# First task of the towers: S1 and S2 summed in the last chunk, six low parts made by GpSimd in place of VectorE, and a last fold with a summed identity

## The chip, the cores and the metric

One NeuronCore of a Trainium2 chip runs one launch of the kernel. The time is device microseconds of one execution. TensorE is PE in the profile (its weight loads PEld), VectorE is DVE, ScalarE is ACT, GpSimd is POOL, and the queue of SyncE that issues the transfers is SPq.

## The reference, cut to what matters

```
x (2048,1024)  We (8,1024,1024)  Wg (4,8,1024)  Wt1 (4,512,1024)  Wt2 (4,512)
expert_out = relu(einsum('bd,ehd->bhe', x, We))
gate       = softmax(einsum('bd,ted->bet', x, Wg), axis=1)
gated      = einsum('bhe,bet->bht', expert_out, gate)
h1         = relu(einsum('bht,tkh->bkt', gated, Wt1))
out        = einsum('bkt,tk->bt', h1, Wt2)
```

All of it is float32.

## The kernel before

**Numbers in two parts.** Each float32 operand of TensorE is split: ScalarE copies it to fp32r (the high part, `right_highs` and `left_highs`, lines 729 and 775), and a subtraction gives what is left over (the low part). A product of a 128x128 stationary block and 512 columns is then three matmuls for each of four k blocks: high by high (L980), high by low (L982), low by high (L984). So one product is 12 matmuls, and PE cannot start it before the low parts are there.

**Two stages.** The experts take 32 steps (four chunks of 512 rows, eight steps each). Then come the towers: four tasks, each of a first unit (`first_unit`: four right operands of gated blocks, numbered 0 to 3, 16 products) and a second unit (`second_unit`: a Winograd scheme of seven right operands W11, W21, T1, T2, T3, W22, T4 against seven left operands A11, A12, S1, S2, S3, S4, A22, two products each, in this order). T1 to T4 are sums of gated blocks (`tower_weight_sum`, L1300), S1 to S4 are sums of the blocks of Wt1 (`x_sum`, L1213). S1 needs A21 and A22; S2 = A11 - S1; S4 = A12 + S2; S3 = A21 - A11. S4 is written over A12, S3 over S1, so they wait until the low parts of those are made. A gated block comes from DRAM, is turned by a transpose on VectorE (`turn`, L1284), gets its high part on ScalarE and its low part (two pieces of 128x1024) on GpSimd (`right_lows`, L638), except operand 3 and W22, which VectorE does in one instruction (`tower_lows`, L1306). All low parts of left operands of the towers are VectorE's (`left_lows`, L1218, 128x1024 each).

**What sets the order.** Each engine's list is written out by hand, in order, and semaphores tie the lists. Four things matter here:

- VectorE's list in the first unit of task 0: turn 3; low A22; sums S1, S2; low 3; low S1; two heads of C11; turns of W11 and T1; sum T1; turn W21; two heads of C21 and a reduction; sum S4; lows S2, S4; sum S3; turn W22; sums T2, T3; two heads of C12; low S3; two heads of C22 and a reduction. A head (L1323, L1326) multiplies a finished bank with Wt2 and adds it up; PE may open the bank again only after that. The second unit begins with sum T4, two turns for the next task, and `add_c11` (L1246).
- ScalarE's list in the second unit (lines of `copy_p1`, `copy_p5`, `copy_v`): after the copies of product 0 it has high T3, high A11 of the next task, the two relus that wait for `add_c11`, high W22, high A12, `copy_p5` twice, and then `copy_v`. PE's fifth product of that unit (T3) waits for `copy_v` (the terms of L794).
- SyncE's queue: W21 is loaded into the place of operand 3 and so waits for that one's low part; W22 and the next task's operands 1 and 2 stand behind it in the queue.
- GpSimd's list: lows of 0, 1, 2, W11, W21, T1, T2, T3, T4, then 0 of the next task. Before operand 0 it makes a 128x128 identity (`unit_matrix`).

The last chunk's steps 4 to 6 have no sums on VectorE; chunks 1 and 2 have sums S1, S2, S3 there, for the next chunk. In the last step ScalarE makes the highs of A11, A12, A21 and A22 of task 0; those of S1 and S2 stand at the head of the first unit. At the end `fold_results` adds up groups of 32 partitions: for each of four column blocks of the identity and each of two result tiles one matmul (128 by 32 stationary, 128 columns, float32), eight in all.

Of the kernel before, what the change touches and what calls it, by code (L numbers as in the profile page):

```python
# [55 lines left out]
LEFT_ORDER = ((A21, A12, A22, S1, S2, S4, S3), (A11, A12, S1, A22, S2, S3, S4)) + (tuple(range(7)),) * 2  # L56
LOW_BY_POOL = ((S3,), (A22, S2, S3), (A22, S4), (A22, S4))
TOWER_LEFT_ORDER = (A11, A12, A21, A22, S1, S2, S4, S3)
LOW_BY_DVE = ((A21, A12, A22, S1, S2, S4), (A11, A12, S1, S4)) + ((A11, A12, S1, S2, S3),) * 2


def mmoe_kernel(nc, x, we, wg, wt1, wt2, out):
# [25 lines left out]
    with ExitStack() as ctx:  # L88
# [34 lines left out]
        unit_matrix = expd[:, :, :].rearrange("p g e -> p (g e)")  # L123
        HALF_RESULTS = TASKS // 2 * CHUNKS * ROW_BLOCKS
# [57 lines left out]
        unit_made = sem("unit_made")  # L182
        unit_turned = sem("unit_turned")
# [66 lines left out]
        def low_on_dve(m):  # L250
            if m >= EXPERT_RIGHTS:
                return (m - EXPERT_RIGHTS) % TOWER_RIGHTS in (3, QUARTERS + W22)
            if m < FIRST:
                return False
            S, j = step_of(m)
            return j == W22 and (S < STEPS - 1 or S > STEPS and 0 < S % STEPS < STEPS - 1)
# [37 lines left out]
        for c in range(SETS):  # L294
            for j in LEFT_ORDER[c] if c < CHUNKS else TOWER_LEFT_ORDER:
                lefts[c, j] = len(lefts) + 1

        def low_counts(by, c, j):
            if c >= CHUNKS:
                return (sum(len(some) for some in by) + (c - CHUNKS) * len(TOWER_LEFT_ORDER)  # L300
                        + TOWER_LEFT_ORDER.index(j) + 1)
            return sum(len(by[d]) for d in range(c)) + by[c].index(j) + 1
# [73 lines left out]
        def wait_left_low(engine, c, j):  # L376
            if c >= CHUNKS or j in LOW_BY_DVE[c]:
                engine.wait_ge(left_low_made, low_counts(LOW_BY_DVE, c, j))
            else:
                engine.wait_ge(left_low_by_pool, low_counts(LOW_BY_POOL, c, j))  # L380

# [240 lines left out]
        def _(pool):  # L622
# [63 lines left out]
            for m in range(operand(STEPS, T1), RIGHTS):  # L686
                S = step_of(m)[0]
                if m == EXPERT_RIGHTS:
                    pool.wait_ge(chain, CHUNKS * 4)
                    nc.gpsimd.memset(unit_matrix, 0.0).then_inc(unit_zero, 1)  # L690
                    pool.wait_ge(unit_zero, 1)
                    nc.gpsimd.affine_select(out=unit_matrix, in_=unit_matrix, compare_op=ALU.not_equal, fill=1.0,
                                            base=0, pattern=[[-1, P]], channel_multiplier=1).then_inc(unit_made, 1)
                if m < EXPERT_RIGHTS and S % STEPS == 0:
                    if m == operand(S, T2):
                        left_lows(S // STEPS, A22)
                        if S == STEPS:
                            left_lows(1, S2)
                            left_lows(1, S3)
                    if m == operand(S, T3) and S > STEPS:  # L700
                        left_lows(S // STEPS, S4)
                if not low_on_dve(m):
                    right_lows(m)
                if m == operand(STEPS, T4):
                    add_to_first_spare(T2)
                if m == operand(STEPS + 1, T4):
                    add_to_first_spare(T4)

        @block.scalar
        def _(act):  # L710
# [85 lines left out]
            def next_left(S, j):  # L796
                if S == ALL_STEPS - 1:
                    if j in (A11, A12, S3, A22):
                        left_highs(CHUNKS, A21 if j == S3 else j)
                elif S % STEPS == STEPS - 1:  # L800
                    left_highs(S // STEPS + 1, j)
# [113 lines left out]
            for t in range(TASKS):  # L915
# [4 lines left out]
                left_highs(L, S1)  # L920
                left_highs(L, S2)
                if t:
                    right_highs(tower_right(t, 3))
# [51 lines left out]
        def _(pe):  # L975
# [164 lines left out]
            def fold_results():  # L1140
                pe.wait_ge(unit_made, 1)
                pe.wait_ge(unit_reduced, TASKS * CHUNKS)
                for q in range(P // B):
                    for n in range(2):
                        last = nc.tensor.matmul(bank_a[n][0:B, 0:HALF_RESULTS], unit_matrix[:, q * B:(q + 1) * B],
                                                results[n], start=q == 0, stop=q == P // B - 1)
# [11 lines left out]
        def _(dve):  # L1158
# [181 lines left out]

            def first_unit(t):
                S, L, banks = unit(t, 0), CHUNKS + t, unit_banks(t)
                if t == 0:
                    turn(t, 3)
                left_lows(L, A22)
                x_sum(L, S1)
                x_sum(L, S2)
                if t == 0:
                    tower_lows(t, 3)
                left_lows(L, S1)  # L1350
                if t:
# [3 lines left out]
                if t:  # L1355
                    tower_lows(t, 3)
                turn(t, QUARTERS + W11)
# [8 lines left out]
                x_sum(L, S4)  # L1366
                left_lows(L, S2)
                left_lows(L, S4)
                x_sum(L, S3)
# [5 lines left out]
                left_lows(L, S3)  # L1375
# [47 lines left out]
            def expert_step(S):  # L1423
# [16 lines left out]
                if 0 < c < CHUNKS - 1 and s in (4, 5, 6):  # L1440
# [108 lines left out]
```

## Time and profile before

| what | value |
|---|---|
| median of 3 runs | 1622.18 us (1622.12 to 1623.09) |
| profiled execution | 1621.45 us, its span 1619.7 us |
| PE busy | 1588.7 us (98% of the span) |
| DVE, ACT, POOL busy | 1341.0, 870.2, 1192.8 us |
| granted clock of TensorE, mean | 0.995 |

The profiled execution lies 0.7 us below the median. Its span is the stretch from the first to the last instruction, and 1.75 us lie around it. A busy PE means that matmuls overlap; a stretch in which PE is busy for less than its length has a stall in it.

### The profile page before, as it was taken

The numbers are of one execution on the slowest core, as the hardware profiler recorded it, in microseconds if no ns is written. First come the engines' busy times: TensorE is split into PE (matmuls) and PEld (weight loads), VectorE is DVE, ScalarE is ACT, GpSimd is POOL, SyncE is SP. The second block draws the span as 40 slices with busy tenths as digits, with TensorE's granted clock in tenths as the row PEclk, the third lists the DMA queues.
The fourth block names the chain that finished last, engine by engine and source line by source line (L and its number), as shares of the span: only waits on it lengthen the run. The fifth ranks groups of instructions, "written<-read, shape, count | busy, mean of one in ns | idle before, by whom it ended". The sixth has DMA issues, their size and how long they took to land.

```text
span 1619.7 us, 18759 instructions
## 1 busy us (share of the span) xinstructions
PE 1588.7 (98%) x7040; PEld 1313.3 (81%) x7040; DVE 1341.0 (83%) x1546; ACT 870.2 (54%) x913; POOL 1192.8 (74%) x370
## 2 busy tenths in 40 slices
PE   8999999999999999999999999999999997999998
PEld 6888888877888888888888888888888776888887
DVE  7888888988778879887787798776868999899994
ACT  6566656645555555555555655555555335454542
POOL 5678878997876978887768788766778466474744
PEclk9999999999999999999999999999999999999999
DMA  7888988777767654765776557668657695666610
GB/s 262 263 250 261 352 259 269 258 242 262 237 256 254 222 200 166 276 208 196 244 279 216 189 177 263 206 210 286 230 205 184 180 182 104 130 130 130 130 27 1
DMA packets 114587, 340.10 MB, mean 210 GB/s; under 512 B 9408, under 2 KB 77120, under 8 KB 77632
## 3 DMA queue, kind: packets, MB, share of 16 engines
q1 hardware_dynamic: 111344, 319.23, 60.9%
q0 software_dynamic: 2592, 18.88, 6.0%
q8 instruction: 56, 0.92, 0.2%
q10 hardware_dynamic: 560, 0.79, 0.2%
q14 instruction: 35, 0.29, 0.1%
HBM read 272.77 MB, written 71.34 MB: 212 GB/s over the span
## 4 chain that ended last, share of the span: by engine, by line
PE 85%; DVE 7%; issue 4%; POOL 1%; DMA 1%; ACT 1%; DVEq 0%; SPq 0%; ACTq 0%
PE bank_b L980 16%; PE bank_b L984 16%; PE bank_b L982 16%; PE bank_e L980 8%; PE bank_e L984 8%; PE bank_e L982 8%; PE bank_a L980 4%; PE bank_a L984 4%; PE bank_a L982 4%; DVE gated L1276 3%; DMA blocks<-gated 1%; POOL right_low L638 1%; DVE raw L1284 1%; DVE left_low L1218 1%; POOL left_low L631 1%
## 5 line engine op out<-in xcount | busy, mean ns | idle before, releaser
L638 POOL TENSOR_TENSOR right_low<-raw,right_high 128x1024 fp32r<-128x1024 f32 (+1 forms) x271 | 990.5, 3684 | 298.9 <-ACT right_high L729 298.9
L980 PE MATMUL bank_b<-right_high,left_high 128*128 128x512 f32 x1280 | 499.6, 390 | 9.8 <-ACT terms L794 9.6
L982 PE MATMUL bank_b<-right_low,left_high 128*128 128x512 f32 x1280 | 498.5, 389 | 0.0
L984 PE MATMUL bank_b<-right_high,left_low 128*128 128x512 f32 x1280 | 498.5, 389 | 0.0
L729 ACT ACTIVATE right_high<-raw 128x2048 fp32r<-128x2048 f32 (+1 forms) x257 | 437.6, 1719 | 109.5 <-DVE raw L1284 54.4
L980 PEld LDWEIGHTS bank_b<-right_high,left_high 128*128 128x128 f32 x1280 | 240.7, 188 | 61.3 <-ACT terms L794 10.9
L984 PEld LDWEIGHTS bank_b<-right_high,left_low 128*128 128x128 f32 x1280 | 240.6, 188 | 50.2
L982 PEld LDWEIGHTS bank_b<-right_low,left_high 128*128 128x128 f32 x1280 | 240.7, 188 | 49.9
L1276 DVE SCALAR_TENSOR_TENSOR gated<-bank_a,gate,gated 128x512 f32<-128x512 f32 x384 | 257.0, 743 | 4.3 <-ACT bank_a L779 3.7
L980 PE MATMUL bank_e<-right_high,left_high 128*128 128x512 f32 x640 | 249.6, 390 | 3.7 <-DVE gated L1323 2.1
L982 PE MATMUL bank_e<-right_low,left_high 128*128 128x512 f32 x640 | 249.0, 389 | 0.0
L984 PE MATMUL bank_e<-right_high,left_low 128*128 128x512 f32 x640 | 249.0, 389 | 0.0
L779 ACT ACTIVATE bank_a<-bank_a 128x512 f32<-128x512 f32 x150 | 86.2, 579 | 240.8 <-DVE bank_a L1246 124.4
L1276 DVE SCALAR_TENSOR_TENSOR gated<-bank_e,gate,gated 128x512 f32<-128x512 f32 x256 | 171.5, 743 | 14.7 <-ACT bank_e L779 14.3
L1276 DVE SCALAR_TENSOR_TENSOR gated<-bank_b,gate,gated 128x512 f32<-128x512 f32 x256 | 171.2, 741 | 0.0
L1252 DVE TENSOR_TENSOR bank_a<-bank_b,terms 128x512 f32<-128x512 f32 x70 | 47.8, 694 | 134.4 <-issue 83.7
L980 PE MATMUL bank_a<-right_high,left_high 128*128 128x512 f32 x360 | 142.3, 395 | 9.6 <-DVE right_low L1490 6.9
L980 PEld LDWEIGHTS bank_e<-right_high,left_high 128*128 128x128 f32 x640 | 120.1, 188 | 30.3 <-DVE gated L1323 2.5
L982 PE MATMUL bank_a<-right_low,left_high 128*128 128x512 f32 x360 | 141.8, 394 | 0.0
L984 PE MATMUL bank_a<-right_high,left_low 128*128 128x512 f32 x360 | 141.5, 393 | 0.0
L984 PEld LDWEIGHTS bank_e<-right_high,left_low 128*128 128x128 f32 x640 | 120.1, 188 | 25.1
L982 PEld LDWEIGHTS bank_e<-right_low,left_high 128*128 128x128 f32 x640 | 120.2, 188 | 24.8
(91 smaller groups left out, 1604.0 us busy)
## 6 DMA issues: line engine op xcount, KB each, us to landing
raw<-spare SPq DMA_DIRECT2D x96, 1024.0 KB, 4.8
raw<-we SPq DMA_DIRECT2D x93, 1024.0 KB, 5.4
blocks<-gated SPq DMA_DIRECT2D x32, 1024.0 KB, 8.7
raw<-blocks SPq DMA_DIRECT2D x80, 256.0 KB, 5.6
spare<-x_raw SPq DMA_DIRECT2D x18, 1024.0 KB, 6.5
gated<-blocks SPq DMA_DIRECT2D x48, 256.0 KB, 6.0
spare<-raw SPq DMA_DIRECT2D x11, 1024.0 KB, 6.9
x_raw<-wt SPq DMA_DIRECT2D x32, 256.0 KB, 7.8
```

What stands on the lines that cost most here:

```text
L631: nc.gpsimd.tensor_tensor(low_part, whole, high_part, ALU.subtract).then_inc(left_low_by_pool, 1)
L638: nc.gpsimd.tensor_tensor(part(right_low, m, k), loaded(m, k), part(right_high, m, k).bitcast(F32), ALU.subtract).then_inc(low_made, 1)
L729: nc.scalar.activation(part(right_high, m, k), loaded(m, k), ACT.Copy).then_inc(high_made, 1)
L779: nc.scalar.activation(bank[:, :], bank[:, :], ACT.Relu).then_inc(relu_made, 1)
L980: nc.tensor.matmul(bank[:, :], lhs_high[:, k, :], right_high[b][:, k, :], start=opens and k == 0, stop=False, skip_group_check=not opens)
L982: nc.tensor.matmul(bank[:, :], lhs_high[:, k, :], right_low[b][:, k, :], start=False, stop=False, skip_group_check=not opens)
L984: last = nc.tensor.matmul(bank[:, :], lhs_low[:, k, :], right_high[b][:, k, :], start=False, stop=k == KQ - 1, skip_group_check=not opens)
L1218: nc.vector.tensor_tensor(low_part, whole, high_part, ALU.subtract).then_inc(left_low_made, 1)
L1252: nc.vector.tensor_tensor(bank_a[h][:, :], v_bank(S)[h][:, :], term[h], ALU.add).then_inc(c22_added, 1)
L1276: last = nc.vector.scalar_tensor_tensor(out=acc, in0=bank[:, :], scalar=g, in1=acc, op0=ALU.mult, op1=ALU.add)
L1284: nc.vector.transpose(tile, tile).then_inc(turned, 1)
```

## The change

- VectorE sums S1 and S2 of task 0 in steps 4 and 5 of the last chunk; ScalarE makes their highs in the last step, each after the last product that reads the old S1 or S2.
- GpSimd makes the lows of A22, S1 and S2 between the lows of operands 1 and 2, the low of operand 3 (two pieces), the low of S4 before W21's and the low of S3 before T2's. VectorE no longer makes these six.
- VectorE's first unit of task 0 becomes: turn 3; two heads of C11; a reduction that sums the four column blocks of the identity into `fold_matrix` (128x32, in `gate`); sums S4, S3; turns W11, T1; sum T1; turn W21; heads of C21 and reduction; turn W22; sums T2, T3; heads of C12 and C22; reduction.
- The last fold is two matmuls with `fold_matrix` in place of eight with slices of `unit_matrix`. Tasks 1 to 3 keep their lists.

```diff
+LEFT_ORDER = ((A21, A12, A22, S1, S2, S4, S3), (A11, A12, S1, A22, S2, S3, S4), *(tuple(range(7)),) * 2,
+              (A11, A12, S1, S2, A21, A22, S4, S3), *(TOWER_LEFT_ORDER,) * 3)
+LOW_BY_POOL = ((S3,), (A22, S2, S3), (A22, S4), (A22, S4), (A22, S1, S2, S4, S3), (), (), ())
+LOW_BY_DVE = ((A21, A12, A22, S1, S2, S4), (A11, A12, S1, S4), *((A11, A12, S1, S2, S3),) * 2, (A11, A12, A21),
+              *(TOWER_LEFT_ORDER,) * 3)
...
+                n = (m - EXPERT_RIGHTS) % TOWER_RIGHTS
+                return n == QUARTERS + W22 or n == 3 and m > EXPERT_RIGHTS + 3
...
+                if m == tower_right(0, 2):
+                    left_lows(CHUNKS, A22)
+                    left_lows(CHUNKS, S1)
+                    left_lows(CHUNKS, S2)
+                if m == tower_right(0, QUARTERS + W21):
+                    left_lows(CHUNKS, S4)
+                if m == tower_right(0, QUARTERS + T2):
+                    left_lows(CHUNKS, S3)
...
             def next_left(S, j):
                 if S == ALL_STEPS - 1:
-                    if j in (A11, A12, S3, A22):
+                    if j != S4:
                         left_highs(CHUNKS, A21 if j == S3 else j)
...
-                pe.wait_ge(unit_made, 1)
+                pe.wait_ge(units_folded, 1)
                 pe.wait_ge(unit_reduced, TASKS * CHUNKS)
-                for q in range(P // B):
-                    for n in range(2):
-                        last = nc.tensor.matmul(bank_a[n][0:B, 0:HALF_RESULTS], unit_matrix[:, q * B:(q + 1) * B],
-                                                results[n], start=q == 0, stop=q == P // B - 1)
+                for n in range(2):
+                    last = nc.tensor.matmul(bank_a[n][0:B, 0:HALF_RESULTS], fold_matrix, results[n], start=True,
+                                            stop=True)
...
+            def fold_units():
+                dve.wait_ge(unit_made, 1)
+                nc.vector.tensor_reduce(fold_matrix, unit_matrix.rearrange("p (q r) -> p r q", r=B), AX_X, ALU.add
+                                        ).then_inc(units_folded, 1)
...
-                left_lows(L, A22)
-                x_sum(L, S1)
-                x_sum(L, S2)
-                if t == 0:
-                    tower_lows(t, 3)
-                left_lows(L, S1)
-                if t:
+                else:
+                    left_lows(L, A22)
+                    x_sum(L, S1)
+                    x_sum(L, S2)
+                    left_lows(L, S1)
                     turn(t, 3)
                 head(S, C11, 0, banks[C11][0])
                 head(S, C11, 1, banks[C11][1])
                 if t:
                     tower_lows(t, 3)
+                else:
+                    fold_units()
+                    x_sum(L, S4)
+                    x_sum(L, S3)
...
-                if 0 < c < CHUNKS - 1 and s in (4, 5, 6):
+                if 0 < c < CHUNKS - 1 and s in (4, 5, 6) or c == CHUNKS - 1 and s in (4, 5):
                     x_sum(c + 1, S1 + s - 4)
```

## Rows read from the trace of the kernel before

**Rows 1.** Stretches: length, then busy time of PE, PEld, DVE, ACT, POOL; clock, DMA.
```profile
1340.00:1360.00 20.00, 12.14 (x47) 9.96 (x48) 17.70 (x15) 13.17 (x14) 10.18 (x5) 0.83 0.86 156
...
1480.00:1520.00 40.00, 40.00 (x178) 33.15 (x177) 38.27 (x26) 21.82 (x22) 28.83 (x10) 1.00 0.79 161
```

**Rows 2.** Waits of PE, the whole span: total, times, longest.
```profile
PE bank_b L980 <- ACT terms L794: 9.6, 2, 8.2
...
PE bank_a L980 <- DVE left_low L1218: 2.8, 1, 2.8
PE bank_e L980 <- DVE gated L1323: 2.1, 1, 2.1
```

**Rows 3.** Timeline of PE around its three stalls: start, length, instruction, idle before.
```profile
1285.89 0.78 PE L980 MATMUL bank_a<-right_high,left_high 128*128 128x512 f32 x1 [2.77 <-DVE left_low L1218]
...
1293.09 0.39 PE L980 MATMUL bank_e<-right_high,left_high 128*128 128x512 f32 x1
...
1325.50 0.39 PE L984 MATMUL bank_a<-right_high,left_low 128*128 128x512 f32 x1
1327.98 0.50 PE L980 MATMUL bank_e<-right_high,left_high 128*128 128x512 f32 x1 [2.09 <-DVE gated L1323]
...
1339.26 0.39 PE L984 MATMUL bank_b<-right_high,left_low 128*128 128x512 f32 x1
1347.86 0.80 PE L980 MATMUL bank_b<-right_high,left_high 128*128 128x512 f32 x1 [8.21 <-ACT terms L794]
...
1350.92 0.39 PE L982 MATMUL bank_b<-right_low,left_high 128*128 128x512 f32 x1
...
1354.79 0.39 PE L980 MATMUL bank_e<-right_high,left_high 128*128 128x512 f32 x1
```

**Rows 4.** Timeline of VectorE in task 0, 1284 to 1342.
```profile
1284.65 1.18 DVE L1218 TENSOR_TENSOR left_low<-x_raw,left_high 128x1024 fp32r<-128x1024 f32 x1
1285.76 6.73 DVE L1213 TENSOR_TENSOR x_raw<-x_raw 128x1024 f32<-128x1024 f32 x2
1292.41 2.28 DVE L1306 TENSOR_TENSOR right_low<-raw,right_high 128x2048 fp32r<-128x2048 f32 x1
...
1312.43 2.50 DVE L1218 TENSOR_TENSOR left_low<-x_raw,left_high 128x1024 fp32r<-128x1024 f32 x2
...
1318.32 4.52 DVE L1300 TENSOR_TENSOR raw<-gated 128x2048 f32<-128x2048 f32 x1
...
1333.48 3.88 DVE L1300 TENSOR_TENSOR raw<-raw 128x2048 f32<-128x2048 f32 x1
1337.29 4.49 DVE L1284 STREAM_TRANSPOSE raw<-raw 128x2048 f32<-128x2048 f32 x2
```

**Rows 5.** Timeline of ScalarE before PE's third stall ends.
```profile
1342.40 1.18 ACT L779 ACTIVATE bank_a<-bank_a 128x512 f32<-128x512 f32 x2 [12.19 <-DVE bank_a L1246]
...
1347.19 1.09 ACT L794 ACTIVATE terms<-bank_b 128x512 f32<-128x512 f32 x2
```

**Rows 6.** Timeline of GpSimd in task 0.
```profile
1284.62 6.79 POOL L638 TENSOR_TENSOR right_low<-raw,right_high 128x1024 fp32r<-128x1024 f32 x2 [12.57 <-ACT right_high L729]
...
1320.66 8.84 POOL L638 TENSOR_TENSOR right_low<-gated,right_high 128x1024 fp32r<-128x1024 f32 x2
...
1350.16 4.76 POOL L638 TENSOR_TENSOR right_low<-raw,right_high 128x1024 fp32r<-128x1024 f32 x2 [8.25 <-ACT right_high L729]
```

**Rows 7.** The load of W21 in SyncE's queue, and its landing (issues from 1294).
```profile
1294.72 1.90 SPq L411 DMA_DIRECT2D raw<-blocks  x4
...
raw<-blocks SPq DMA_DIRECT2D x4, 256.0 KB, 4.6
```

**Rows 8.** Timeline of PE in the last fold: its first and its last matmul of eight.
```profile
1613.65 0.61 PE L1145 MATMUL bank_a<-shifted,expd 128*32 128x128 f32 x2 [3.02 <-DVE last_results L1338]
...
1616.61 0.60 PE L1145 MATMUL bank_a<-last_results,expd 128*32 128x128 f32 x2
```

**Rows 9.** Timeline of VectorE, chunk 2, step 4: sum S1 of the next chunk.
```profile
828.32 5.62 DVE L1213 TENSOR_TENSOR x_raw<-x_raw 128x1024 f32<-128x1024 f32 x1
```

More of the change, by code:

```diff
@@ L54 @@
 LEFT_OF_QUARTER = ((A11, A21), (A12, A22), (A11, A21), (A12, A22))
-LEFT_ORDER = ((A21, A12, A22, S1, S2, S4, S3), (A11, A12, S1, A22, S2, S3, S4)) + (tuple(range(7)),) * 2
-LOW_BY_POOL = ((S3,), (A22, S2, S3), (A22, S4), (A22, S4))
 TOWER_LEFT_ORDER = (A11, A12, A21, A22, S1, S2, S4, S3)
-LOW_BY_DVE = ((A21, A12, A22, S1, S2, S4), (A11, A12, S1, S4)) + ((A11, A12, S1, S2, S3),) * 2
+LEFT_ORDER = ((A21, A12, A22, S1, S2, S4, S3), (A11, A12, S1, A22, S2, S3, S4), *(tuple(range(7)),) * 2,
[3 more added lines that the diff above has]
+              *(TOWER_LEFT_ORDER,) * 3)
 def mmoe_kernel(nc, x, we, wg, wt1, wt2, out):
@@ L123, in mmoe_kernel @@
         unit_matrix = expd[:, :, :].rearrange("p g e -> p (g e)")
+        fold_matrix = gate[:, 0:B // EXPERTS, :].rearrange("p g e -> p (g e)")
         HALF_RESULTS = TASKS // 2 * CHUNKS * ROW_BLOCKS
@@ L182, in mmoe_kernel @@
         unit_made = sem("unit_made")
+        units_folded = sem("units_folded")
         unit_turned = sem("unit_turned")
@@ L251, in low_on_dve @@
             if m >= EXPERT_RIGHTS:
-                return (m - EXPERT_RIGHTS) % TOWER_RIGHTS in (3, QUARTERS + W22)
+                n = (m - EXPERT_RIGHTS) % TOWER_RIGHTS
+                return n == QUARTERS + W22 or n == 3 and m > EXPERT_RIGHTS + 3
             if m < FIRST:
@@ L294, in mmoe_kernel @@
         for c in range(SETS):
-            for j in LEFT_ORDER[c] if c < CHUNKS else TOWER_LEFT_ORDER:
+            for j in LEFT_ORDER[c]:
                 lefts[c, j] = len(lefts) + 1
         def low_counts(by, c, j):
-            if c >= CHUNKS:
-                return (sum(len(some) for some in by) + (c - CHUNKS) * len(TOWER_LEFT_ORDER)
-                        + TOWER_LEFT_ORDER.index(j) + 1)
             return sum(len(by[d]) for d in range(c)) + by[c].index(j) + 1
@@ L376, in wait_left_low @@
         def wait_left_low(engine, c, j):
-            if c >= CHUNKS or j in LOW_BY_DVE[c]:
+            if j in LOW_BY_DVE[c]:
                 engine.wait_ge(left_low_made, low_counts(LOW_BY_DVE, c, j))
@@ L919, in _ @@
                     right_highs(tower_right(t, 3))
-                left_highs(L, S1)
-                left_highs(L, S2)
-                if t:
+                else:
+                    left_highs(L, S1)
+                    left_highs(L, S2)
                     right_highs(tower_right(t, 3))
@@ L1343, in first_unit @@
                 if t == 0:
-                    turn(t, 3)
-                left_lows(L, A22)
-                x_sum(L, S1)
-                x_sum(L, S2)
-                if t == 0:
-                    tower_lows(t, 3)
-                left_lows(L, S1)
-                if t:
+                    turn(0, 3)
+                else:
[3 more added lines that the diff above has]
+                    left_lows(L, S1)
                     turn(t, 3)
@@ L1356, in first_unit @@
                     tower_lows(t, 3)
+                else:
+                    fold_units()
+                    x_sum(L, S4)
+                    x_sum(L, S3)
                 turn(t, QUARTERS + W11)
@@ L1365, in first_unit @@
                 reduce_unit(S, 0, 1, C21)
[L1366 to L1369, printed above, removed]
+                if t:
+                    x_sum(L, S4)
+                    left_lows(L, S2)
+                    left_lows(L, S4)
+                    x_sum(L, S3)
                 turn(t, QUARTERS + (W21 if t else W22))
@@ L1374, in first_unit @@
                 head(S, C12, 1, banks[C12][1])
-                left_lows(L, S3)
+                if t:
+                    left_lows(L, S3)
                 head(S, C22, 0, banks[C22][0])
```

## The prediction

> **What bounds the kernel now.** I read the stretches first. PE is busy 40.00 of 40 us in task 2 and just as full in nearly all of the span, but in task 0, between 1340 and 1360, only 12.14 of 20 us [rows 1]. So PE sets the end, and only what shortens its stalls or its own work can help. The list of PE's waits then says which stalls there are in the towers: 8.2 us for ScalarE's terms of L794 (`copy_v`), 2.8 us for a left low part of VectorE, 2.1 us for a head [rows 2]. All three stand in task 0; the other waits of that list lie in the experts and at the end. The timeline of PE gives their full price. The plain pace is 17 matmuls from 1350.92 to 1354.79, or 0.2275 us each, 2.72 us for a product of 12 [rows 3].
>
> - Stall A (low of A22, seventh product of the first unit): 2.77 us idle. Then the clock is down: 24 matmuls take 7.20 us from 1285.89 to 1293.09, where 24 at the plain pace take 5.44, so 1.76 more. 4.5 us [rows 3].
> - Stall B (head of C12): 1325.50 to 1327.98 is 2.48 us for one matmul of 0.23: 2.25 us [rows 3].
> - Stall C (`copy_v`): 1339.26 to 1347.86 less 0.23 is 8.37; the next 7 matmuls take 3.06 for 1.59, so 1.47 more. 9.8 us [rows 3].
>
> Together 16.6 us. That is all that the first edit can give.
>
> Why they are there is read from VectorE's rows: it runs without a rest from 1284.65 to 1342, and A22's low, the head and `add_c11` simply come late in its list. ScalarE waits 12.19 us for `add_c11`, and `copy_v` stands behind it: from 1341.7 to 1347.8, when the first of the pair at 1347.19 ends, it is 6.1 us [rows 4, 5].
>
> **A property of the two engines that decides the sum.** VectorE's subtraction of 128x2048 takes 2.28 us at 1292.41, when GpSimd rests, and one of 128x1024 takes 1.25 (two in 2.50). But the two sums at 1285.76 take 6.73 us for 2.4 us of work, while GpSimd has two pieces running from 1284.62; these take 6.79 us, where two take 4.76 at 1350.16 with VectorE in a transpose. And T2's sum takes 4.52 while GpSimd's pieces take 4.4 each (8.84 for two) [rows 4, 6]. The numbers fit if a two-input instruction in SBUF on one engine keeps that of the other out until it ends, and the two take turns: 1.2 + 2.4 + 1.2 + 2.4 is 7.2. Transposes and heads (which read PSUM) run beside GpSimd. So I charge a GpSimd piece 2.4 us, VectorE's sum 2.25 (1024: 1.2), and each that waits adds the length of the other.
>
> The Trainium skill says the same in "GPSIMD Engine Reference", 8. Key points: GpSimd shares its SBUF interfaces with VectorE, with contention against instructions of two SBUF inputs. Its 4.1 Engine selection speaks against this change: elementwise work belongs on VectorE, GpSimd being about 2 times slower with two inputs. The trace agrees (4.76 us against 2.28 for the same 128x2048), and by that rule alone six low parts cost 17 us of GpSimd to free 9 us of VectorE. What it would do here is the second rival below.
>
> **Part 1, what leaves VectorE in the stretch.** Low A22 1.2; sums S1, S2 6.7; low 3 2.3; low S1 1.2; lows S2, S4 2.5; low S3 1.2 to 2.4. 15 to 16 us [rows 4]. `add_c11` came at 1341.7, so it could come at 1326.4 if nothing new came up. PE, without stalls, would be in the same place as follows: the seventh product was due at 1283.1 (1285.89 - 2.77), so the task begins 6 x 2.72 before, at 1266.8, the second unit 16 x 2.72 later, at 1310.3, and its operands follow 5.44 apart: T1 1321.2, T2 1326.7, T3 1332.1. `copy_v` would be done at 1332.5. The rest of this part is what delays VectorE in its new list.
>
> **Part 2, the new list in time.** Turn 3 still ends at 1284.65. A22's low is now made from about 1272, when GpSimd has finished operand 1, 11 us before PE asks: stall A is gone. Lows of S1 and S2 follow until 1280, in a time in which GpSimd rested 12.57 us [rows 6]; VectorE has only bank work then. Operand 2 is turned at the same time as before, so its low starts at 1284.6 and its two pieces end near 1287.0 and 1289.5, as VectorE waits for relus; PE, no longer stalled, wants them at 1288.6 and 1289.9. Cost 0, with 0.4 us of cover; if one sum gets in between, 1.2.
>
> VectorE then: heads of C11 until 1289.0 (the relus stand behind ScalarE's high of operand 3). The sum of the identity: no row shows it; it is a reduction of 128 elements, between 0 and the 0.7 us of a reduction of 512. I take 0.3; the wait for the identity, made 35 us before, is nothing. Sums S4 and S3, in turns with GpSimd's two pieces of operand 3, to 1294.3; turns of W11 and T1 to 1298.9; T1's sum at 4.4 to 1303.2. Operand 3's low ends at 1296.6, where VectorE had it at 1294.7; the load of W21 waits for it, takes 1.9 to issue and 4.6 to land [rows 7]: 1303.1, so it costs nothing. Turn W21 to 1305.4, heads and reduction 3.0, turn W22 to 1310.7 (its load is 1.9 us later too, 4.8 us behind W21's: 1308), sums T2 and T3 at 4.4 each [rows 4] to 1319.5, heads of C12 to 1321.1. PE wants the first of them at 1321.2: stall B goes, with little to spare. Heads of C22 and reduction 3.0; sum T4 between 2.25 and the 3.88 of before [rows 4], I take 2.9; two turns 4.49: `add_c11` at 1331.5. Plus 6.1: `copy_v` at 1337.6 against PE's 1332.1.
>
> GpSimd: high of W21 at 1307.3. Then W21 (2 pieces), T1 (2), S3 (1), T2 (first piece): 6 x 2.4 = 14.4, and three sums of VectorE between them at 2.25: 1328.5 with the start. PE wants T2's first piece at 1326.7: a new stall of 1.8 to 2.3 us, with a further 1 us for the second piece. With it PE reaches T3 at 1335.1, and `copy_v` adds 2.5. So the stalls left in task 0 are 5.5 us, and I add 0.5 for the clock after them (0 if each is short like stall B, 1.8 at most as after A [rows 3]). 6.0 in place of 16.6: **10.6 us gained**.
>
> **Part 3, the rest.** The two sums in steps 4 and 5 of the last chunk: at worst such a one waits for a whole 4.6 us piece of GpSimd; in chunk 2 it took 5.62 us in the same step [rows 9], and PE was full there. I take 0; if the cover went, 1 to 3 us each. The highs of S1 and S2 in ScalarE's last step, 1 us each, push `copy_v` by 0.7 with 2 us of cover, and VectorE's next work by 0.4. Later tasks: each had PE full, with VectorE busy 38.27 of 40 us in one stretch [rows 1]; arriving earlier by 10 us they may show 0 to 0.7 us of stall each. I take 0.2 in all.
>
> The fold: 8 matmuls start within 1613.65 to 1616.61, 7 intervals of 0.423; six fewer is **2.5 us** [rows 8], on the path, since nothing runs beside it. Bounds 2.2 to 2.8.
>
> Sum: 10.6 - 0.2 + 2.5 = 12.9 of the profiled execution's 1621.45: 1608.5. The median stands 0.7 above it: **1609.2 us**.
>
> **Rivals.**
>
> - *All stalls go.* If VectorE and GpSimd meet less often than I charge, `copy_v` is in time: 16.6 + 2.5 = 19.1, 1603.1 us. For it: 15 us leave the list; against it: every charge above that I could check in the rows was of the long kind. 0.12.
> - *GpSimd becomes the bound.* From W21's high on, each piece meets an instruction of VectorE and lasts 4.4 us as at 1320.66 [rows 6] instead of 2.4: the 6 pieces and T3's two end at 1307.3 + 8 x 4.4 = 1342.5; PE, which wants T3's second piece at 1333.5, waits 9.0 us in sum, plus 1.5 for the clock as after C. 16.6 - 10.5 + 2.5 = 8.6 gained, 1613.6. Against it: VectorE has only three sums there. 0.14.
> - *Slower.* The same mechanism, when W21, whose load stands behind GpSimd's operand 3, is late as well. Its price is GpSimd's whole list moved: it decides from the point where T3's second piece comes later than 1351: 1333.5 plus the 16.6 of before, less 1.5 for the clock, plus the fold's 2.5. That needs a start of 1316 rather than 1307 with 4.4 us a piece. About 1625. For it: 4.4 was seen; against it: the load has no reason to be 9 us late. 0.04.
> - *Nothing much.* The stalls only move: GpSimd's T2 is late and `copy_v` too, and the tasks behind begin to stall since their slack is spent, so that PE gets back only the fold, 2.5 us, 1619.7. 0.06.
>
> **How the numbers follow.** My forecast has 0.64. The range takes it and parts of its two neighbours: 1604 to 1614.5. No change within 0.2% (3.2 us, about what can be told here) has the last rival, 0.07 with edges; slower 0.04; faster 0.89.
>
> **What would show it.** Right: no wait of PE for a left low of A22 and none for the head of C12; a wait for GpSimd's low of T2 of some 2 us near 1327; the wait for L794 down from 8.2 to some 2.5 us; two matmuls in L1145's place and the end 2.5 us nearer; PE full in the last chunk's steps 4 and 5. Wrong: PE's waits in task 0 above 10 us in sum, or a wait of more than 2 us in tasks 1 to 3, or a stall at operand 2, whose cover I put at 0.4 us.

## The result, and the profile after

The changed kernel takes 1611.34 us (median of 5, 1610.71 to 1614.12) against 1622.18 for the kernel before; the ratio is 0.9932, interval 0.9915 to 0.9949. So 10.8 us are gained; 13.0 were forecast, as 1609.2. The profiled execution has a span of 1609.5 us, where that of before had 1619.7. Two executions below, the profiled one of the kernel with operand 3's low back on VectorE (3983 us) and one of the kernel with two edits together (9181 us), were slow ones, and no median or ratio here counts them.

Line numbers have moved: L980/L982/L984 are now L991/L993/L995, `copy_v` L794 is L805, `x_sum` L1213 is L1223, `turn` L1284 is L1294, the tower sums L1300 are L1310, `add_c11` L1246 is L1256, the low parts of GpSimd L638 are L641 (left ones L634), the fold L1145 is L1155.

The waits of PE in the changed kernel, whole span; they answer [rows 2]:

```profile
PE bank_b L991 <- ACT terms L805: 3.8, 3, 2.3
PE bank_b L991 <- POOL right_low L641: 3.0, 2, 2.6
PE bank_a L1155 <- DVE last_results L1348: 3.0, 1, 3.0
```

The wait for a left low and that for a head are gone, that for `copy_v` went from 8.2 to 2.3 us, and GpSimd's low of T2 is new with 3.0. The stretches of the towers, columns as in [rows 1]:

```profile
1320.00:1340.00 20.00, 14.91 (x55) 10.81 (x53) 18.65 (x16) 8.22 (x9) 16.58 (x6) 0.91 0.89 177
1340.00:1360.00 20.00, 19.81 (x81) 16.23 (x82) 18.43 (x18) 13.12 (x14) 15.94 (x7) 0.91 0.86 158
1474.00:1514.00 40.00, 40.00 (x178) 33.14 (x177) 37.37 (x25) 23.33 (x25) 29.88 (x11) 1.00 0.81 161
```

PE is full in tasks 1 to 3 as before, and what is left of the stalls lies between 1326 and 1344. The timeline of PE there answers [rows 3]; its last row is the last product matmul of the kernel:

```profile
1326.91 0.39 PE L995 MATMUL bank_e<-right_high,left_low 128*128 128x512 f32 x1
1327.69 0.47 PE L991 MATMUL bank_b<-right_high,left_high 128*128 128x512 f32 x1 [0.40 <-POOL right_low L641]
...
1328.93 0.40 PE L995 MATMUL bank_b<-right_high,left_low 128*128 128x512 f32 x1
1331.96 0.50 PE L991 MATMUL bank_b<-right_high,left_high 128*128 128x512 f32 x1 [2.63 <-POOL right_low L641]
...
1340.19 0.80 PE L991 MATMUL bank_b<-right_high,left_high 128*128 128x512 f32 x1 [2.25 <-ACT terms L805]
...
1602.75 0.39 PE L995 MATMUL bank_b<-right_high,left_low 128*128 128x512 f32 x1
```

And the timeline of VectorE, which answers [rows 4]:

```profile
1280.76 4.49 DVE L1294 STREAM_TRANSPOSE raw<-raw 128x2048 f32<-128x2048 f32 x2
...
1304.84 2.31 DVE L1294 STREAM_TRANSPOSE raw<-raw 128x2048 f32<-128x2048 f32 x1 [1.64 <-DMA raw<-blocks]
...
1312.36 3.80 DVE L1310 TENSOR_TENSOR raw<-gated 128x2048 f32<-128x2048 f32 x1
1316.19 4.38 DVE L1310 TENSOR_TENSOR gated<-gated,raw 128x2048 f32<-128x2048 f32 x1
...
1325.18 4.52 DVE L1310 TENSOR_TENSOR raw<-raw 128x2048 f32<-128x2048 f32 x1
1329.62 4.49 DVE L1294 STREAM_TRANSPOSE raw<-raw 128x2048 f32<-128x2048 f32 x2
1334.04 1.26 DVE L1256 TENSOR_TENSOR bank_a<-bank_a,terms 128x512 f32<-128x512 f32 x2
```

**Where the 10.2 us of the span went.** The turns of operands 2 and 3 began at 1280.76 here and at 1280.24 in the kernel before, so +0.5 us lie ahead of task 0's stalls. I call **the stretch** what lies between that point and the start of the last product matmul: before 1610.24 - 1280.24 = 330.0, after 1602.75 - 1280.76 = 322.0, so -8.0. From there to the end of the span it was 9.5 us and is 6.75, so -2.7. The sum is -10.2.

The stretch is the measure for all experiments, since the part ahead of it differs from one execution to the next: the turns began between 1280.2 and 1285.1 us in the thirteen profiles used here, with no edit that explains it (the changed kernel itself had 1280.76 and 1282.04).

### The profile page after: what moved, and what is told of

The parts are those of the page before. It is cut to its first block, busy times and chain, and to the rows that moved or that the text cites. A ratio compares the mean times of both kernels' runs of the same rounds, so it can differ in the third digit from the quotient of the medians.

```text
span 1609.5 us, 18737 instructions
## 1 busy us (share of the span) xinstructions
PE 1586.0 (99%) x7028; PEld 1310.7 (81%) x7028; DVE 1334.9 (83%) x1541; ACT 869.5 (54%) x913; POOL 1205.8 (75%) x377
## 4 chain that ended last, share of the span: by engine, by line
PE 84%; DVE 7%; issue 3%; DMA 2%; POOL 2%; ACT 1%; SPq 0%; DVEq 0%; ACTq 0%
PE bank_b L991 16%; PE bank_b L993 16%; PE bank_b L995 16%; PE bank_e L991 8%; PE bank_e L993 8%; PE bank_e L995 8%; PE bank_a L991 4%; PE bank_a L993 4%; PE bank_a L995 4%; DVE gated L1286 3%; POOL right_low L641 2%; DMA blocks<-gated 1%; DVE left_low L1228 1%; DVE raw L1294 1%; ACT right_high L740 1%
## 5 line engine op out<-in xcount | busy, mean ns | idle before, releaser
L641 POOL TENSOR_TENSOR right_low<-raw,right_high 128x1024 fp32r<-128x1024 f32 (+1 forms) x273 | 993.9, 3672 | 286.5 <-ACT right_high L740 286.5
L991 PE MATMUL bank_b<-right_high,left_high 128*128 128x512 f32 x1280 | 500.5, 391 | 6.9 <-ACT terms L805 3.8
L995 PE MATMUL bank_b<-right_high,left_low 128*128 128x512 f32 x1280 | 499.2, 390 | 0.0
L993 PE MATMUL bank_b<-right_low,left_high 128*128 128x512 f32 x1280 | 499.2, 390 | 0.0
L991 PEld LDWEIGHTS bank_b<-right_high,left_high 128*128 128x128 f32 x1280 | 241.1, 188 | 59.3 <-ACT terms L805 5.0
L995 PEld LDWEIGHTS bank_b<-right_high,left_low 128*128 128x128 f32 x1280 | 240.9, 188 | 50.5
L993 PEld LDWEIGHTS bank_b<-right_low,left_high 128*128 128x128 f32 x1280 | 241.2, 188 | 49.5
L991 PE MATMUL bank_e<-right_high,left_high 128*128 128x512 f32 x640 | 249.8, 390 | 1.5 <-issue 1.2
L993 PE MATMUL bank_e<-right_low,left_high 128*128 128x512 f32 x640 | 249.1, 389 | 0.0
L995 PE MATMUL bank_e<-right_high,left_low 128*128 128x512 f32 x640 | 249.0, 389 | 0.0
L1262 DVE TENSOR_TENSOR bank_a<-bank_b,terms 128x512 f32<-128x512 f32 x70 | 47.7, 693 | 132.0 <-issue 82.9
L991 PE MATMUL bank_a<-right_high,left_high 128*128 128x512 f32 x360 | 141.2, 392 | 6.8 <-DVE right_low L1509 6.8
L991 PEld LDWEIGHTS bank_e<-right_high,left_high 128*128 128x128 f32 x640 | 120.1, 188 | 28.6 <-issue 1.8
L993 PE MATMUL bank_a<-right_low,left_high 128*128 128x512 f32 x360 | 141.0, 392 | 0.0
L995 PE MATMUL bank_a<-right_high,left_low 128*128 128x512 f32 x360 | 141.0, 392 | 0.0
L995 PEld LDWEIGHTS bank_e<-right_high,left_low 128*128 128x128 f32 x640 | 120.1, 188 | 25.2
L993 PEld LDWEIGHTS bank_e<-right_low,left_high 128*128 128x128 f32 x640 | 120.2, 188 | 24.6
```

The costliest lines, as they stand in the source:

```text
L641: nc.gpsimd.tensor_tensor(part(right_low, m, k), loaded(m, k), part(right_high, m, k).bitcast(F32), ALU.subtract).then_inc(low_made, 1)
L991: nc.tensor.matmul(bank[:, :], lhs_high[:, k, :], right_high[b][:, k, :], start=opens and k == 0, stop=False, skip_group_check=not opens)
L993: nc.tensor.matmul(bank[:, :], lhs_high[:, k, :], right_low[b][:, k, :], start=False, stop=False, skip_group_check=not opens)
L995: last = nc.tensor.matmul(bank[:, :], lhs_low[:, k, :], right_high[b][:, k, :], start=False, stop=k == KQ - 1, skip_group_check=not opens)
L1262: nc.vector.tensor_tensor(bank_a[h][:, :], v_bank(S)[h][:, :], term[h], ALU.add).then_inc(c22_added, 1)
```

## The experiments

Theory at the outset: in task 0 VectorE's list sets the pace, together with GpSimd's, because each keeps the other's two-input instructions out. Rivals: GpSimd alone is the bound; only the place of `copy_v` in ScalarE's list is the cause; every microsecond taken from VectorE counts in full.

**The fold alone**, on the kernel before.

```diff
-                for q in range(P // B):
-                    for n in range(2):
-                        last = nc.tensor.matmul(..., unit_matrix[:, q * B:(q + 1) * B], results[n], ...)
+                for n in range(2):
+                    last = nc.tensor.matmul(..., fold_matrix, results[n], start=True, stop=True)
```

> The kernel before with the last fold alone (summed identity, two matmuls). Theory: the six matmuls that go lie alone at the end, so the span falls by 2.6 us, as the fold went from 3.6 to 1.0 us between the last result and the copy in the changed kernel; the 0.3 us reduction on VectorE in task 0 is early enough not to show, or costs at most 0.3. Ratio 0.9984. Rival: the gain is partly clock or chance of the run and the fold alone gives under 1 us.

Measured: ratio 0.9983 (0.9974 to 0.9993), medians 1621.65 and 1623.63. From the first fold matmul to the copy it took 0.63 us, where the kernel before had 3.59 [rows 8] (1613.65 to 1617.24). The timeline of its end:

```profile
1617.54 0.38 PE L1146 MATMUL bank_a<-shifted,gate 128*32 128x128 f32 x2 [3.02 <-DVE last_results L1339]
1617.76 0.38 PE L1146 MATMUL bank_a<-last_results,gate 128*32 128x128 f32 x2
1618.17 0.48 DVE L1519 COPY raw<-bank_a 32x128 f32<-32x128 f32 x2 [0.78 <-PE bank_a L1146]
```

The fold gives what was expected, and not under 1 us as the rival had it; but the rival's clock is in it, as the 3.59 us ran at half clock and the 0.63 at full (more below, under the fold). Its stretch was 331.3 against 330.0, of which at most 0.4 are the new reduction on VectorE (0.37 us); the rest is how long the clock stayed down after its stalls (2.5 us more than the plain pace after that of `copy_v`, where it was 1.5), so two profiles of the same stretch differ by about 1 us.

**The sums alone**, on the kernel before.

```diff
-                    if j in (A11, A12, S3, A22):
+                    if j != S4:
...
-                x_sum(L, S1)
-                x_sum(L, S2)
+                if t:
+                    x_sum(L, S1)
+                    x_sum(L, S2)
...
-                if 0 < c < CHUNKS - 1 and s in (4, 5, 6):
+                if 0 < c < CHUNKS - 1 and s in (4, 5, 6) or c == CHUNKS - 1 and s in (4, 5):
```

> The kernel before with sums S1, S2 in steps 4 and 5 of the last chunk and their highs in the last step; all low parts stay on VectorE, the fold is the old one. Theory (VectorE's list with turn-taking against GpSimd): stall A stays at about 4.5 us, since A22's low still stands behind two turns; the list is 6.7 us shorter, but VectorE then meets GpSimd in other places, so PE reaches operand T3 2 to 4.5 us earlier. Rival: the whole 6.7 us of VectorE's time is on the path, and the span falls by 6.7 us or more. Second rival: the sums cost their place in the last chunk and nothing is gained.

Measured: ratio 0.9983 (0.9974 to 0.9993), medians 1621.32 and 1623.63; the stretch is 329.0, 1.0 us less, and the wait for `copy_v` is 8.2 us as before. PE restarts after that wait 65.4 us behind the turns (1347.03 - 1281.66) where it was 67.6, so 2.2 us earlier, within what was expected; the half clock after it then costs 2.7 us instead of 1.5. The timeline of VectorE says why 6.7 us of sums gave so little:

```profile
1281.66 4.49 DVE L1284 STREAM_TRANSPOSE raw<-raw 128x2048 f32<-128x2048 f32 x2
1286.07 1.18 DVE L1218 TENSOR_TENSOR left_low<-x_raw,left_high 128x1024 fp32r<-128x1024 f32 x1
1288.19 3.46 DVE L1306 TENSOR_TENSOR right_low<-raw,right_high 128x2048 fp32r<-128x2048 f32 x1 [0.94 <-ACT right_high L729]
1291.57 3.42 DVE L1218 TENSOR_TENSOR left_low<-x_raw,left_high 128x1024 fp32r<-128x1024 f32 x1
...
1340.89 1.26 DVE L1246 TENSOR_TENSOR bank_a<-bank_a,terms 128x512 f32<-128x512 f32 x2
```

The low of operand 3 had taken 2.28 us and that of S1 1.2; now 3.46 and 3.42. They have taken over the waits for GpSimd's two pieces that the sums had before them. From the turns to `add_c11` it is 59.2 us against 61.5: 2.2 us less, about what two sums of 1.2 cost without a wait. The full-price rival falls. In the stretch what is left of it, 1.0 us, is too small to tell from 0. The medians differ by 2.3 us; between the profiles another 1.3 us lie behind the last product matmul (8.15 us to the end of the span in place of 9.46), where the old fold happened to run at full clock for most of its length, and that is no work of this edit.

**Two lows on GpSimd in place of six**: the changed kernel, with the lows of S1, S2, S4, S3 back on VectorE.

```diff
-LOW_BY_POOL = (..., (A22, S1, S2, S4, S3), (), (), ())
+LOW_BY_POOL = (..., (A22,), (), (), ())
```

> The changed kernel, but the lows of S1, S2, S4, S3 are VectorE's again (in the places of the kernel before; sums S4, S3 too), so GpSimd makes only A22 and operand 3. Theory: stall A is gone, 4 us of work come back to VectorE, and copy_v is late by some 4 us more; 3 to 6 us slower than the changed kernel, the fold's gain stays. Rival (GpSimd is the bound in the first task): with three fewer pieces on GpSimd the wait for T2's low of 3.0 us goes and the kernel is as fast as the changed one or faster by up to 3 us.

Measured: ratio 0.9972 (0.9962 to 0.9981); the stretch is 327.8, so 5.8 us longer than the changed kernel's. Its waits of PE in the towers:

```profile
PE bank_b L985 <- ACT terms L799: 5.8, 1, 5.8
PE bank_a L1149 <- DVE last_results L1342: 3.0, 1, 3.0
PE bank_e L985 <- DVE gated L1327: 2.8, 1, 2.8
```

The head is late again and `copy_v` by 5.8. So the four small lows, with the earlier place of sums S4 and S3 that they allow, are worth the larger part of the gain, and GpSimd alone is not the bound: with fewer pieces on it the kernel is slower.

**The low of S3 behind T2's** on GpSimd's list, in the changed kernel.

```diff
-                if m == tower_right(0, QUARTERS + T2):
+                if m == tower_right(0, QUARTERS + T3):
                     left_lows(CHUNKS, S3)
```

> The changed kernel with the low of S3 behind T2's on GpSimd's list (T3's product needs it, T2's does not). PE's wait for T2's low falls from 3.0 us to under 1. Theory (copy_v, behind VectorE's add_c11, sets the end of that stretch): PE then waits the same time more for copy_v; no change, 0 to 0.7 us faster by the clock. Rival (GpSimd's list is the bound): the whole 2.4 us is gained.

Measured: ratio 0.995 (0.9934 to 0.9967); the stretch is 321.85, the same as the changed kernel's 322.0. PE's wait for T2's low is gone and comes back, with the half clock that followed it, at `copy_v`:

```profile
PE bank_b L991 <- ACT terms L805: 7.5, 1, 7.5
```

As the theory said: the new wait for GpSimd cost nothing, because a later one was there anyway.

**The changed kernel once more**, for the runs below.

> The changed kernel once more, as the neighbour of the three below on the same chip. From VectorE's turn of operand 2 to the end of the span: 328.7 us as in its first profile (339.5 in the kernel before), within 0.5; a ratio of about 0.993 to the kernel before.

Measured: 1613.20 us, ratio 0.9938 (0.9922 to 0.9955); the stretch is 322.5. From the turns to the end of its span it is 329.2.

**`copy_v` early**: its first half ahead of the relus that wait for `add_c11`, in task 0.

```diff
+                if t == 0:
+                    copy_v(S, 0)
                 for h in range(2):
                     act.wait_ge(c11_added, step(S, h))
                     relu_of(bank_a[h])
...
-                copy_v(S, 0)
+                if t:
+                    copy_v(S, 0)
                 copy_v(S, 1)
```

> The changed kernel with the first copy_v of task 0 ahead of ScalarE's two relus that wait for add_c11. The wait of PE for L805 (2.3 us) at operand T3 goes. Theory (VectorE's list as a whole is behind, PE only shows it at copy_v): the stall comes back within task 0 or at the start of task 1, at add_c22, at the second copy_v or at a low part, and the stretch from turn 2 to the end changes by less than 1.2 us. Rival (only the place of copy_v in ScalarE's list is the cause): 2.3 us and the half clock after it, 1.6 us, are gained.

Measured: 1610.75 us (1610.49 to 1611.17) beside 1613.20 (1612.79 to 1614.45) on the same chip, ratio to the kernel before 0.9921 (0.9906 to 0.9936). The stretch is 319.4, so 3.1 us less than its neighbour's. The timeline of ScalarE:

```profile
1337.03 0.60 ACT L805 ACTIVATE terms<-bank_b 128x512 f32<-128x512 f32 x1 [4.17 <-PE bank_b L998]
1337.53 1.08 ACT L790 ACTIVATE bank_a<-bank_a 128x512 f32<-128x512 f32 x2
...
1342.22 0.61 ACT L805 ACTIVATE terms<-bank_b 128x512 f32<-128x512 f32 x1
```

The first copy now waits for PE, not PE for it, and the second ends at 1342.83, just before PE's second product of T3 at 1343.17, so PE has no wait at T3 in task 0. But part of the stall comes back 83 us later, at the same `copy_v` in task 1, where the changed kernel had no wait:

```profile
1423.28 0.50 PE L994 MATMUL bank_b<-right_high,left_high 128*128 128x512 f32 x1 [0.97 <-ACT terms L805]
```

That costs 1.1 us, so of some 4.3 us gained until then 3.1 are left. My theory had the return right in kind (VectorE's list is behind, and PE shows it at the next `copy_v`) and wrong in size, as it left less than 1.2 us of gain; the rival's 3.9 us is nearer, but the place of `copy_v` in ScalarE's list is not the only cause.

**Two turns late**: those for task 1 behind the low of W22.

```diff
-                if next_task:
+                if next_task and t:
                     turn(t + 1, 1)
                     turn(t + 1, 2)
                 add_c11(S, 0)
...
                 tower_lows(t, QUARTERS + W22)
+                if t == 0:
+                    turn(1, 1)
+                    turn(1, 2)
```

> The changed kernel with the two turns for task 1 (4.5 us) behind VectorE's low of W22 instead of ahead of add_c11, in task 0. add_c11 comes 4.5 us earlier, copy_v too, and PE's wait there goes, or becomes one for T3's low on GpSimd. Theory (VectorE's list as a whole is behind): the 4.5 us come back at add_c22 or at task 1's first products; between 1.5 us faster and 2.5 us slower. Rival (only the order ahead of add_c11 is the cause): 2.3 to 3.9 us faster.

Measured: 1614.97 us, ratio 0.9948 (0.9933 to 0.9963); the stretch is 324.3, 1.8 longer than its neighbour's. Its waits of PE in task 0, and VectorE behind `add_c11`:

```profile
PE bank_b L991 <- DVE bank_a L1262: 3.5, 1, 3.5
PE bank_b L991 <- POOL right_low L641: 3.1, 2, 2.6
```
```profile
1331.94 1.28 DVE L1256 TENSOR_TENSOR bank_a<-bank_a,terms 128x512 f32<-128x512 f32 x2
...
1338.63 4.49 DVE L1294 STREAM_TRANSPOSE raw<-raw 128x2048 f32<-128x2048 f32 x2
1343.06 6.56 DVE L1228 TENSOR_TENSOR left_low<-x_raw,left_high 128x1024 fp32r<-128x1024 f32 x2
```

Here the theory holds: the time comes back at `add_c22` (L1262), with another 0.5 us at `copy_v` in task 1, and the two lows, 2.35 us in the changed kernel, take 6.56, as GpSimd is now busy beside them.

**Short turns**: the same two turns on 32 of 2048 columns only; the kernel leaves the other columns unturned.

```diff
+                            tile = slots[slot(m)][:, :, :].rearrange("p k n -> p (k n)")[:, 0:B]
...
+                            nc.vector.transpose(tile, tile).then_inc(turned, 1)
```

> The changed kernel in which these two turns of task 0 take only 32 of 2048 columns (the rest of task 1's operands 1 and 2 is left unturned: work left out). Theory: 4.2 us less work on VectorE, none of it to be made up later, so here the stall of 2.3 us at copy_v and its half clock go for good, and 2.3 to 3.9 us are gained. Rival (GpSimd's list is the bound): PE waits for T3's low instead, and less than 1 us is gained.

Measured: 1610.72 us, ratio 0.992 (0.9905 to 0.9935); the stretch is 317.75, 4.8 less than its neighbour's, more than the 2.3 to 3.9 expected (by the medians it is 2.5). `copy_v` is no wait any more, neither in task 0 nor in task 1. So less work on VectorE is worth it where the same work moved back is not.

**Operand 3's low back on VectorE**, behind the heads of C11.

```diff
-                return n == QUARTERS + W22 or n == 3 and m > EXPERT_RIGHTS + 3
+                return n in (3, QUARTERS + W22)
```

> The changed kernel with the low of operand 3 back on VectorE, behind its two heads of C11 (one instruction of 2.25 us in place of two GpSimd pieces of 2.4). Theory (the two engines share one resource for two-input work in SBUF, so 2.25 us on VectorE cost its list less than 4.8 us on GpSimd that it must wait for): VectorE's list is as long as before within 1 us, W21 is loaded earlier, and the stretch from turn 2 to PE's last matmul is the same within 1.5 us. Rival (every low part taken from VectorE shortens its list by its own length): 2.3 us slower or more.

Measured: 1612.43 us (median of 3, 1612.22 to 1615.68), ratio 0.994 (0.9924 to 0.9957), that of the changed kernel (0.9938 and 0.9932). The full-price rival, 2.3 us or more slower, isn't borne out by the median; the interval would still allow for it. What the theory says of VectorE's list and of the stretch is not shown, as this kernel has no profile that could be set beside the others; the kernel with three edits, below, has this low on VectorE too.

**Early `copy_v` and S3 behind T2.** Both edits together.

> The changed kernel with the first copy_v early (which gave 2.6 to 3.2 us by itself) and the low of S3 behind T2's (which gave nothing by itself). Theory (the two stalls lie one behind the other, each hides the other's cure): with copy_v out of the way the wait of 3 us for T2's low and the half clock behind it are now worth something, 1 to 4 us on top of the early copy_v, limited by T3's low and add_c22. Rival (GpSimd's and VectorE's lists are full): PE waits for T3's low or add_c22 instead and nothing is gained beyond the early copy_v.

Measured: 1613.01 us (median of 3, 1612.69 to 1614.15), ratio 0.9939 (0.9923 to 0.9956); the stretch is 319.4, that of the early `copy_v` alone. PE's waits in the towers:

```profile
PE bank_b L994 <- ACT terms L805: 2.7, 2, 1.9
PE bank_b L994 <- POOL right_low L641: 2.3, 2, 1.7
```

```profile
1338.92 0.47 PE L994 MATMUL bank_b<-right_high,left_high 128*128 128x512 f32 x1 [1.68 <-POOL right_low L641]
...
1344.69 0.50 PE L994 MATMUL bank_b<-right_high,left_high 128*128 128x512 f32 x1 [1.86 <-ACT terms L805]
...
1425.02 0.50 PE L994 MATMUL bank_b<-right_high,left_high 128*128 128x512 f32 x1 [0.86 <-ACT terms L805]
```

The rival had the outcome: nothing is gained beyond the early `copy_v`, and T3's low on GpSimd is a wait now (1.68 and 0.62 us). But it is not the wait that ends last. That is the second `copy_v`, still behind `add_c11`: PE starts T3's second product 59.6 us after the turns, where it was 59.8 with the early `copy_v` alone. And at `copy_v` of task 1 both kernels restart 139.9 us after the turns. So VectorE's list takes back what the new order on GpSimd gives.

**These two and operand 3's low on VectorE.**

> Both, and the low of operand 3 back on VectorE as well. Theory: GpSimd's list is 4.8 us shorter ahead of W21, but W21's turn, not GpSimd, gates what follows; the same as with both alone, within 1 us. Rival: GpSimd's list was the bound left, and another 1 to 2 us are gained.

Measured: 1610.04 us (1608.19 to 1610.75), ratio 0.9918 (0.9903 to 0.9932); the stretch is 318.2, 1.2 less than with the two, and the medians of these neighbours lie 3.0 us apart. The first lies near what two profiles can tell apart, but a row goes with it: the turn of W21 no longer waits for its load (1.84 us with the two), as the low that this load waits for is finished earlier on VectorE. It begins 22.6 us after the turns in place of 24.3, `add_c11` 52.1 in place of 53.5, and `copy_v` of task 1 is no wait any more. So my theory had W21's turn as the gate, and missed that this edit opens it. Together with the equal ratio of that low alone, above, this suggests that of the six low parts that of operand 3 was not worth moving to GpSimd. This and the early `copy_v` alone are the fastest here of those that leave nothing out; between them the intervals leave it open.

**T1's low short on GpSimd**: the probe for the shared resource. GpSimd takes 32 of each 512 columns of T1's low and leaves the rest out.

```diff
+                    if m == tower_right(0, QUARTERS + T1):
+                        lo, wh, hi = part(right_low, m, k), loaded(m, k), part(right_high, m, k).bitcast(F32)
+                        nc.gpsimd.tensor_tensor(lo[:, :, 0, :], wh[:, :, 0, :], hi[:, :, 0, :],
+                                                ALU.subtract).then_inc(low_made, 1)
+                        continue
```

> The changed kernel, but GpSimd's two pieces of T1's low in task 0 take only 32 of each 512 columns (the rest of that low part is left out), so GpSimd has nearly nothing in SBUF while VectorE sums T2 and T3. Theory (an instruction with two SBUF inputs on one engine keeps the other's out): the sums take 2.3 us each in place of 3.8 and 4.4, add_c11 comes 3 to 4 us earlier, and the stretch from turn 2 to PE's last matmul is 3 to 6 us shorter. Rival (these sums are slow by their operands or by the transfers that run beside them): they stay at 3.8 and 4.4 us, and only PE's wait for T2's low goes, which alone was worth nothing.

Measured: 1610.61 us, ratio 0.9925 (0.9908 to 0.9941); the stretch is 317.6, 4.4 us less than in the changed kernel's first profile. VectorE's three sums of T2, T3 and T4:

```profile
1313.23 3.80 DVE L1315 TENSOR_TENSOR raw<-gated 128x2048 f32<-128x2048 f32 x1
1317.07 2.30 DVE L1315 TENSOR_TENSOR gated<-gated,raw 128x2048 f32<-128x2048 f32 x1
...
1323.97 2.45 DVE L1315 TENSOR_TENSOR raw<-raw 128x2048 f32<-128x2048 f32 x1
```

T3's sum takes 2.30 us in place of 4.38 and T4's 2.45 in place of 4.52, on the same operands and beside transfers that are as dense (242 GB/s from 1317 to 1320, where the changed kernel had 232 from 1316 to 1321). T2's stays at 3.80: it stands behind W21's second piece, which was left whole; so of the two sums that I had named, one fell. T4's fell because the first piece of T2's low, begun at 1321.88, was nearly through when it began. From the turns to `add_c11` it is 48.85 us against 53.3. So the long sums are waits for a piece of GpSimd.

## Why the prediction came out as it did

- **Stall A goes**: right. GpSimd made the low of A22 between 1272.5 and 1275, PE's seventh product began without a wait.
- **Stall B goes**: right, no idle time (0.20 us in the second profile of the changed kernel). PE lost 0.2 us there by two matmuls 0.34 us apart, with the granted clock at 1.00; what slowed them stays open.
- **The wait for T2's low**: forecast 1.8 to 2.3 plus 1.0 us; measured 0.40 and 2.63 idle.
- **`copy_v`**: forecast stall 2.5, measured 2.25; but PE reached operand T3 later than forecast too. Counted from the turns (which were 0.5 later), PE's restart after it was forecast at 57.4 us and came at 59.4: 2.1 us late. Here is **the step that was mis-sized**. Two terms of VectorE's list: the load of W21 landed later (its issue at 1296.64 took 3.14 us where [rows 7] had 1.90), its turn waited 1.64 us for it, and began 1.2 later than my 1303.1 plus 0.5; and T4's sum took 4.52 us where I took 2.9, as it came behind the first piece of T2's low. Their 2.8 us are offset by T2's sum, 3.8 instead of 4.4, and small ones.
- **The clock after the stalls**: I took 0.5 us. The granted clock of the changed kernel, by stretch (last columns: clock, DMA share, GB/s):

```profile
1330.00:1333.00 3.00, 1.04 (x5) 0.87 (x6) 3.00 (x2) 0.13 (x1) 3.00 (x2) 1.00 0.63 110
1333.00:1337.00 4.00, 4.00 (x12) 3.17 (x11) 3.80 (x5) 2.25 (x3) 3.58 (x2) 0.57 1.09 226
1337.00:1340.00 3.00, 0.94 (x5) 0.43 (x3) 2.23 (x2) 3.00 (x5) 0.00 (x0) 1.00 0.32 56
1340.00:1343.00 3.00, 2.81 (x7) 2.23 (x8) 3.00 (x4) 2.42 (x3) 0.50 (x1) 0.50 0.68 165
```

  The clock stood at half (1.2 in place of 2.4 GHz) for most of 1333 to 1337 and 1340 to 1343. The second spell cost 1.63 us, 1.1 more than I had for all. The first, of about 1.6 (8 matmuls 0.43 us apart in place of 0.23), hid in the wait for `copy_v`: without it PE would have waited 1.6 us longer there. That is also why the stall of `copy_v` agreed although the copy was late: PE came 2.1 us late as well, so the 2.25 us agree by luck. By PE's own time the idle part was as forecast (5.3 us for 5.5), and the half clock of 3.2 us, for which I had 0.5, is what it lost more.
- **The sum of the stretch**: forecast 10.4 less. Minus 2.1 for `copy_v`, minus 1.1 for the clock; plus 0.2 for later tasks, which showed no stall, and 0.6 that I had priced too low in before's stalls: 8.0, as measured.
- **The fold**: forecast 2.5, measured 2.6 between the first fold matmul and the copy (3.59 to 0.98). Part of it is the clock: in the kernel with the sums alone the old eight matmuls began at full clock, 0.22 us apart, and took 2.35 us, where the two of the fold alone took 0.63. So at full clock the edit is worth about 1.7 us, and the agreement with 2.5 holds for a fold that runs at half clock, as [rows 8] did.
- **From the profile to the median**: I added 0.7 us, by which the profiled execution of before lay under its median. That of the changed kernel is its median. So between the profiled executions 12.9 us were forecast and 10.1 came; the medians, 13.0 and 10.8, lie nearer by that luck.
- **The sums in steps 4 and 5**: right. The sum of S1 took 5.62 us again, as in [rows 9], that of S2 1.21, and PE was busy for 20.00 of 20 us in each stretch from 1114 to 1214.
- **The rivals**: that GpSimd becomes the bound is refuted for the changed kernel by the two that took pieces off it (and gave them to VectorE) or put them in another order, and came out slower or the same. With the early `copy_v` and the new order GpSimd's low of T3 is a wait, but the second `copy_v` ends after it.

The turn-taking, read from [rows 4, 6] ahead, is now shown by a run. "GPSIMD Engine Reference" of the Trainium skill, 8. Key points, names the contention for instructions with two SBUF inputs; the trace agrees, and adds the size: nearly a whole piece of GpSimd, 2.1 of 2.4 us, on top of a sum of 2.3. Its 4.1 Engine selection would leave elementwise work on VectorE. The trace bears out the price (a low of 128x1024 takes 2.4 us on GpSimd and 1.2 on VectorE), and yet the kernel with only two of the six on GpSimd was 5.8 us slower in the stretch: what counted was which engine's list PE was waiting for.

## What to carry to other kernels

Busy time of VectorE that overlaps GpSimd's two-input work holds waits: taking an instruction away gives back only its own length, and the wait goes to the next (6.7 us of sums removed, 2.2 us gained in the list). Where a stall has several waits one behind the other, removing an earlier one gives nothing; look for the one that ends last and for what stands needlessly ahead of it in its engine's list: one copy moved ahead of a wait gave 2.5 to 3 us, where this whole change gave 10.8. A cure in one task has to be followed into the next, where the same wait can come back (1.1 us here). And a stall has to be priced with a half clock after it, which is not certain to come: 1.5 to 2.9 us where it came.

## What I had not expected

What a stall costs after its end varies, and not by the size of the stall. After 2.77 us idle (stall A) the kernel before lost 1.8 us at half clock; after 2.76 us idle at the same place the kernel with the fold alone kept the full clock and lost 0.1; after 2.85 us at the head of C12 the kernel with two lows on GpSimd lost 2.9. The third number from the right is the granted clock, for these three in this order:

```profile
1285.80:1290.00 4.20, 4.11 (x11) 3.31 (x12) 4.17 (x3) 1.69 (x2) 4.20 (x2) 0.59 1.23 212
1288.40:1292.60 4.20, 4.14 (x18) 3.43 (x19) 4.17 (x3) 1.66 (x2) 4.20 (x2) 1.00 1.23 213
1327.60:1333.80 6.20, 6.16 (x15) 4.82 (x16) 5.94 (x7) 2.38 (x2) 6.20 (x3) 0.50 0.65 137
```

Others are 1.63 us after 2.25 in the changed kernel at 1340.19, 1.5 after 7.5 with S3 behind T2, and 2.5 after 7.0 in the kernel with the fold alone. After 2.09 idle in the kernel before at 1327.98 it was 0.3, with the granted clock at 1.00. Also, the stages ahead of the towers, which no edit explains, moved the start of task 0 by up to 5 us between profiles, more than most of these experiments are worth. What moves it was not settled.
